# Shared up products moved into the routing, shared down products to the end, rows gathered eight tiles ahead

## The edit

All 32 shared up products stand ahead of the expert tiles: eight at the end of the attention as before, 24 among the routing steps, with the ranks after number 14 and the four list products after 18, 20, 22 and 24. Their order takes the half of groups 2 and 3 that uses the first shared weight buffer ahead of the second half of group 2, so that buffer is free after 24 of them. All 16 down products stand after the expert tiles and go through the S buffers in place of PB. The accumulating stores of the early shared results are gone; VectorE adds each shared result in SBUF. Rows are gathered eight tiles ahead in place of three, and results have eight buffers in place of two. At the end one semaphore covers the four gathers of a block, with three blocks of buffers (12 gathers) in place of eight gathers. The lists also get a third column set and a value `TOKS` with the place's number in it, of which `TOKI` keeps the row alone. Buffers are placed anew.

```diff
+NX = 8
+NY = 8
+NGB = 3
-NG_EARLY = 2
+NSUP = 32
+SUPK = list(range(20)) + list(range(24, 28)) + list(range(20, 24)) + list(range(28, 32))
+HALF0_DONE = 24
+RANK_AT = 14
+LIST_AT = {18: 0, 20: 1, 22: 2, 24: 3}
...
-            for k in range(8, 8 * NG_EARLY):
-                shared_up(k)
-            ranks()
-            for tt in range(4 * NG_EARLY - 4):
-                shared_down(tt)
-            for k in range(TOPK):
-                token_list(k)
-                shared_down(4 * NG_EARLY - 4 + k)
+            for n in range(8, NSUP):
+                shared_up(n)
+                if n == RANK_AT:
+                    ranks()
+                if n in LIST_AT:
+                    token_list(LIST_AT[n])
...
-            for g in range(NG_EARLY, 4):
-                for k in range(8 * g, 8 * g + 8):
-                    shared_up(k)
-                for tt in range(4 * g, 4 * g + 4):
-                    shared_down(tt)
+            for tt in range(NSLOT):
+                shared_down(tt)
...
             w.wait_ge(r_wix, 1)
+            w.wait_ge(pv_done, NJ)
             w.wait_ge(cv_done, 16 * NCV)
             weights13(0)
             weights13(1)
-            for tt in range(4 * NG_EARLY - 4):
-                zadd(tt)
-            w.wait_ge(l_ev, 2)
+            w.wait_ge(r_tok, 2)
             w.wait_ge(g_mm, NSLOT)
-            rows(0)
-            rows(1)
-            rows(2)
+            for i in range(NX):
+                rows(i)
+            w.wait_ge(r_done, 1)
             weights2(0)
             weights2(1)
-            w.wait_ge(r_done, 1)
+            w.wait_ge(s_h3, HALF0_DONE)
+            weights13(2)
             weights2(2)
+            w.wait_ge(s_h3, NSUP)
+            weights13(3)
             weights2(3)
-            for tt in range(4 * NG_EARLY - 4, 4 * NG_EARLY):
-                zadd(tt)
-            for h in range(2):
-                w.wait_ge(z_out[h], 16 * 2 * NG_EARLY)
-            weights13(2)
-            weights13(3)
-            for i in range(NTILE):
-                if i + 3 < NTILE:
-                    rows(i + 3)
-                if i + 4 < NTILE:
-                    weights13(i + 4)
+            for i in range(NTILE + 1):
+                if 1 <= i and i + NX - 1 < NTILE:
+                    rows(i + NX - 1)
                 if 1 <= i and i + 3 < NTILE:
-                    weights2(i + 3)
-            for h in range(2):
-                w.wait_ge(y_out[h], 16 * ((NTILE + 1 - h) // 2))
+                    weights13(i + 3)
+                if 2 <= i and i + 2 < NTILE:
+                    weights2(i + 2)
             w.wait_ge(h3_mm, NTILE)
-            for n in range(TOPK * NSLOT):
-                m, k = n // TOPK, n % TOPK
-                if n >= 8:
-                    w.wait_ge(fa_add, n_after(n - 8))
-                g.indirect_dma_start(gb(n), None, ys_d, ...).then_inc(gb_in[n % 8], 16)
+            for h in range(NY):
+                w.wait_ge(y_out[h], 16 * ((NTILE + NY - 1 - h) // NY))
+            for m in range(NSLOT):
+                w.wait_ge(fa_add, 5 * (m - NGB) + 5)
+                for k in range(TOPK):
+                    g.indirect_dma_start(gb(m)[:, k * D:(k + 1) * D], None, ys_d, ...).then_inc(gb_in[m % NGB], 16)
...
             adds = 0
+            for m in range(NSLOT):
+                w.wait_ge(fb_in[m % 4], 16 * (m // 4 + 1))
+                w.wait_ge(gb_in[m % NGB], 16 * TOPK * (m // NGB + 1))
+                for k in range(TOPK):
                     w.wait_ge(fa_add, adds)
+                    v.scalar_tensor_tensor(fa(m), gb(m)[:, k * D:(k + 1) * D], GW4[:, k * NSLOT + m:k * NSLOT + m + 1],
+                                           fa(m), ALU.mult, ALU.add).then_inc(fa_add, 1)
+                    adds += 1
+                w.wait_ge(fa_add, adds)
+                w.wait_ge(z_ev, m + 1)
+                v.tensor_tensor(fa(m), fa(m), ze(m), ALU.add).then_inc(fa_add, 1)
                 adds += 1
...
             def z_evac(tt):
+                w.wait_ge(s_y, tt + 1)
+                w.wait_ge(y_mm, 2 * NTILE)
+                w.wait_ge(fa_add, 5 * (tt - 8) + 5)
+                s.copy(ze(tt), sbuf_s(("sdown", tt))[:, :]).then_inc(z_ev, 1)
...
+            w.wait_ge(h3_mm, NTILE)
             for h in range(2):
                 w.wait_ge(x2_one[h], 16 * NSLOT // 2)
+            for m in range(NGB):
+                load(m)
+            for m in range(NSLOT):
+                w.wait_ge(fa_add, 5 * m + 5)
+                s.dma_start(out_d[m], fa(m)).then_inc(f_out[m % 4], 16)
+                if m + NGB < NSLOT:
+                    if m + NGB >= 4:
+                        w.wait_ge(f_out[(m + NGB) % 4], 16 * ((m + NGB) // 4))
+                    load(m + NGB)
```

More of the change, by code:

```diff
@@ L130, in tensor_order @@
             o.append(("sup", s - FILL0))
-    for k in range(8, 8 * NG_EARLY):
[L132 to L135, removed]
-    for k in range(TOPK):
-        o += [("list", k)] + early[len(early) - 4 + k: len(early) - 3 + k]
+    for n in range(8, NSUP):
+        o.append(("sup", n))
+        if n == RANK_AT:
+            o.append(("rank", 0))
+        if n in LIST_AT:
+            o.append(("list", LIST_AT[n]))
     o += [("xtp", 0), ("xtp", 1)]
@@ L145, in tensor_order @@
             o.append(("xtp", i + 2))
-    for g in range(NG_EARLY, 4):
-        o += [("sup", k) for k in range(8 * g, 8 * g + 8)] + [("sdown", t) for t in range(4 * g, 4 * g + 4)]
+    o += [("sdown", t) for t in range(NSLOT)]
     return o
 PE = tensor_order()
-S_USE = [x for x in PE if x[0] in ("q", "qk", "fov", "sup", "up")]
-P_USE = [x for x in PE if x[0] in ("pv", "sdown", "down")]
+S_USE = [x for x in PE if x[0] in ("q", "qk", "fov", "sup", "up", "sdown")]
+P_USE = [x for x in PE if x[0] in ("pv", "down")]
 T_USE = [x for x in PE if x[0] in ("pt", "owntp", "keytp", "ftp", "ghi", "glo", "glog", "rank", "xtp") or x == ("list", 0)]
@@ L158 @@
 T_AT = {x: n for n, x in enumerate(T_USE)}
-NS_UP = 32
 class Once:
@@ L257, in build_program @@
         POSI = at("POSI", o + 4288, TOPK * NSLOT, I32)
-        GW4 = at("GW4", o + 4544, TOPK * NSLOT, F32)
-        W13 = [at("W13_0", A_ACC, 8192, BF16), at("W13_1", A_ACC + 16 * KB, 8192, BF16),
-               at("W13_2", A_KV, 8192, BF16), at("W13_3", A_KV + 16 * KB, 8192, BF16)]
+        TOKS = at("TOKS", o + 4544, NTILE, I32)
+        GW4 = at("GW4", o + 4864, TOPK * NSLOT, F32)
+        W13 = [at(f"W13_{n}", A_KV + 16 * KB * n, 8192, BF16) for n in range(4)]
         W2 = [at("W2_0", A_OV, 4096, BF16), at("W2_1", A_OV + 8 * KB, 4096, BF16),
@@ L265, in build_program @@
         SHW2 = [at("SHW2_0", A_ACC + 32 * KB, 4096, BF16), at("SHW2_1", A_ACC + 40 * KB, 4096, BF16)]
-        APR = [at("APR0", A_ACC, 4096, BF16), at("APR1", A_ACC + 8 * KB, 4096, BF16),
-               at("APR2", A_KV + 16 * KB, 4096, BF16), at("APR3", A_KV + 24 * KB, 4096, BF16)]
-        ZB = at("ZB", A_ACC + 16 * KB, 2 * D, F32)
+        APR = [at(f"APR{g}", A_ACC + 8 * KB * g, 4096, BF16) for g in range(4)]
         SIL = at("SIL", A_P, 1024, F32)
         XT = at("XT", A_PT, 2048, BF16)
-        YS = at("YS", A_STG, 2 * D, F32)
-        AT = at("AT", A_STG + 8 * KB, 1024, BF16)
-        XIN = at("XIN", A_LANE, 3 * D, BF16)
+        YS = at("YS", A_Q, NY * D, F32)
+        AT = at("AT", A_STG + 10 * KB, 1024, BF16)
+        XIN = [at(f"XIN{n}", A_LANE + 2 * KB * n if n < 3 else A_STG + 2 * KB * (n - 3), D, BF16) for n in range(NX)]
         TABS = at("TABS", A_OV, NTAB, F32)
@@ L297, in build_program @@
         TOKF = at("TOKF", A_OV + 15232, 80, F32)
[L298 to L303, removed]
+        PADS = at("PADS", A_OV + 15552, 80, F32)
+        LA = at("LA", A_STG, 2 * 2048, BF16)
+        LB = at("LB", A_ACC + 48 * KB, 2 * 48 * NTILE, BF16)
+        PROD = at("PROD", A_LANE, 1280, F32)
+        GB = at("GB", A_KV, NGB * TOPK * D, F32)
+        FA = at("FA", A_KV + 48 * KB, 4 * D, F32)
         ZE = [at("ZE0", A_OV, 4 * D, F32), at("ZE1", A_ACC + 48 * KB, 4 * D, F32)]
@@ L387, in build_program @@
             sem("s_h1"), sem("s_h3"), sem("s_silu"), sem("s_mul"), sem("s_y"), sem("z_ev"))
-        z_out = [sem("z_out0"), sem("z_out1")]
         r_step, r_log, r_exp, r_sel, r_rank, r_rankev = (
             sem("r_step"), sem("r_log"), sem("r_exp"), sem("r_sel"), sem("r_rank"), sem("r_rankev"))
-        r_pos, r_wix, r_done = sem("r_pos"), sem("r_wix"), sem("r_done")
+        r_pos, r_wix, r_tok, r_done = sem("r_pos"), sem("r_wix"), sem("r_tok"), sem("r_done")
         l_ab, l_mm, l_ev = sem("l_ab"), sem("l_mm"), sem("l_ev")
-        x_in = [sem(f"x_in{i}") for i in range(3)]
+        x_in = [sem(f"x_in{i}") for i in range(NX)]
         w13_in = [sem(f"w13_in{i}") for i in range(4)]
@@ L398, in build_program @@
         y_mm, y_ev0, y_ev1 = sem("y_mm"), sem("y_ev0"), sem("y_ev1")
-        y_out = [sem("y_out0"), sem("y_out1")]
-        gb_in, fb_in, fb_out = [sem(f"gb_in{i}") for i in range(8)], [sem(f"fb_in{i}") for i in range(4)], [
```

(125 more changed lines are left out.)

120 lines of the change are left out of this document (46 added, 74 removed).

## The computation

```python
weights, indices = _gate(h, gate_w)      # 16 experts in 4 groups; best 2 groups, then best 4 experts
c = zeros((T, 16)).at[arange(T)[:, None], indices].add(weights)
a = silu(einsum('td,edi->tei', h, w1)) * einsum('td,edi->tei', h, w3)      # inner size 512
y = einsum('tei,eid,te->td', a, w2, c)
z = silu(h @ ws1) * (h @ ws3) @ ws2      # the shared expert, inner size 1024
out = x + y + z
```

## Baseline

| | before |
|---|---|
| time, median of 3 runs | 1734.41 us (1726.24 to 1734.56) |
| profiled execution, slowest core | span 1722.4 us (cores 1685.1 to 1722.4 us) |
| TensorE matmul busy | 1354.7 us (79%) |
| VectorE / ScalarE / GpSimd busy | 745.1 / 568.6 / 363.5 us |
| DMA moved by the core | 300.67 MB |
| chain that ended last | TensorE 54%, DMA 29%, VectorE 7% |
| of it: gathered rows `XIN` / stores `out<-FA` / stores `out<-ZB` | 11% / 7% / 3% |

### Profiler output for the unedited kernel

The page is one execution under the profiler, slowest core; times in us unless marked ns, Lnnn a source line. Parts: engine busy times, 40 slices in busy tenths (PEclk is TensorE's granted clock), DMA queues, the critical chain, the costliest instruction groups (busy, mean ns, idle before and its releaser), DMA issues.

```text
span 1722.4 us, 30544 instructions; the slowest of 8 cores (1685.1 to 1722.4 us)
## 1 busy us (share of the span) xinstructions
PE 1354.7 (79%) x11392; PEld 825.1 (48%) x11392; DVE 745.1 (43%) x1211; ACT 568.6 (33%) x957; POOL 363.5 (21%) x398
## 2 busy tenths in 40 slices
PE   3699959999999887958782258889889979878840
PEld 1344424544454444424331147677677768763310
DVE  4544316565656566534363212223233323325566
ACT  3656425546555565624310011111111111111210
POOL 1000000000000000000001224434344435415542
PEclk9899979999999989979896679999999999989985
DMA  7566897868878899663205666966976784868998
GB/s 164 138 117 127 145 86 144 151 147 147 184 126 200 137 210 203 127 158 89 57 1 147 127 172 191 258 173 203 258 217 207 185 233 156 225 168 268 326 320 293
DMA packets 139313, 300.67 MB, mean 175 GB/s; under 512 B 84192, under 2 KB 84704, under 8 KB 129568
## 3 DMA queue, kind: packets, MB, share of 16 engines
q0 software_dynamic: 49936, 175.19, 45.2%
q1 hardware_dynamic: 89232, 123.54, 26.3%
HBM read 533.22 MB, written 100.14 MB: 368 GB/s over the span
## 4 chain that ended last, share of the span: by engine, by line
PE 54%; DMA 29%; DVE 7%; issue 5%; ACT 2%; POOL 2%; SPq 0%; DVEq 0%; POOLq 0%; ACTq 0%
PE S L1238 13%; PE S L1352 12%; DMA XIN<-xr_d,TOKI 11%; PE PB L1254 10%; DMA out<-FA 7%; PE PB L1369 4%; PE T L1208 4%; PE S L1295 3%; DMA out<-ZB 3%; PE S L1220 3%; PE S L1266 3%; DMA STG<-x_seq 2%; DMA K<-V 2%; DMA out<-ACC 2%; PE PB L1309 1%
## 5 line engine op out<-in xcount | busy, mean ns | idle before, releaser
L1352 PE MATMUL S<-XT,W 128*128 128x128 bf16 x5056 | 311.8, 225 | 0.6 <-DVE XT L963 0.6
L1352 PEld LDWEIGHTS S<-XT,W 128*128 128x128 bf16 x5056 | 302.8, 101 | 1.0 <-issue 0.7
L1238 PE MATMUL S<-K,Q 128*128 128x512 bf16 x1088 | 256.2, 389 | 15.7 <-DVE ACC L780 11.7
L1254 PE MATMUL PB<-V,PTS 128*128 128x512 bf16 x1088 | 250.3, 383 | 4.8 <-DVE ACC L765 4.7
L1238 PEld LDWEIGHTS S<-K,Q 128*128 128x128 bf16 x1088 | 107.4, 100 | 150.8 <-issue 34.2
L983 DVE TENSOR_TENSOR AT<-SIL,S 128x512 bf16<-128x512 f32 x79 | 54.3, 687 | 250.8 <-PE S L1352 250.8
L1254 PEld LDWEIGHTS PB<-V,PTS 128*128 128x128 bf16 x1088 | 103.9, 99 | 119.7 <-issue 10.5
L1369 PE MATMUL PB<-W,AT 128*128 128x512 bf16 x632 | 149.3, 379 | 0.1
L1295 PE MATMUL S<-XF,SHW 128*128 128x512 bf16 x512 | 123.8, 403 | 24.1 <-DVE APR L808 20.2
L1090 ACT COPY PTS<-T 128x1024 bf16<-128x1024 bf16 (+1 forms) x72 | 69.3, 962 | 219.8 <-PE T L1208 219.7
L609 POOL DMA_INDIRECT W<-wb,WIX x79 | 78.3, 991 | 292.8 <-PE S L1352 205.2
(11 more groups left out here) (149 smaller groups left out, 1576.2 us busy)
## 6 DMA issues: line engine op xcount, KB each, us to landing
ys_d<-YS SPq DMA_DIRECT2D x79, 512.0 KB
STG<-x_seq SPq DMA_DIRECT2D x64, 512.0 KB, 6.0
wb<-w_img POOLq DMA_DIRECT2D x32, 1024.0 KB, 11.3
STG<-x_own SPq DMA_DIRECT2D x32, 512.0 KB, 6.2
out<-ACC POOLq DMA_DIRECT2D x16, 512.0 KB, 4.6
FA<-out SPq DMA_DIRECT2D x16, 512.0 KB, 8.3
out<-FA SPq DMA_DIRECT2D x16, 512.0 KB, 9.8
xr_d<-HI POOLq DMA_DIRECT2D x16, 256.0 KB, 2.7
```

The lines of the kernel that those rows point to most:

```text
L1238: i = t.matmul(sbuf_s(x)[:, bank * 512:(bank + 1) * 512], Q[:, d * NT + m * 128:d * NT + (m + 1) * 128], K[:, d * 1024 + bank * 512:d * 10 ...
L1254: i = t.matmul(PB[:, h * 512:(h + 1) * 512], PTS[:, lo:lo + 128], V[:, kt * D + h * 512:kt * D + (h + 1) * 512], start=(kt == 0), stop=(kt ...
L1352: ins = t.matmul(sbuf_s(x)[:, part * 512 + c * 128:part * 512 + (c + 1) * 128], W13[wi(i)][:, lo:lo + 128], two(XT, i, D)[:, d * 128:(d + ...
```

## Measured

The edit saved 5.3% of the run time.

The kernel takes 1639.10 us (median of 4 runs), where the kernel before takes 1734.49 us beside it: a ratio of 0.9472, with a 95% interval of 0.9411 to 0.9532. That is 95 us less, about 5%. Of each kernel one execution was profiled; its slowest core went from a span of 1722.4 us to 1639.5 us, and the median of the eight cores from 1700.0 to 1614.9 us.

The account below looks back on a forecast made before the run. It took TensorE's waits for accumulating stores and gathered rows, then DMA at the end, to bound the kernel: 1734 - 67 (earlier expert start) - 43 (tiles) - nothing (end) = 1624 us, range 1595 to 1664.

Parts of the forecast that it names:

- The start of the expert tiles: Routing, from 889.5 us: without the accumulating stores the experts begin near 957 us in place of 1023.9 us, 67 us earlier.
- the sixteen late up products fill the routing: Routing: sixteen up products moved from the end, 56.5 us for 256 matmuls, occupy TensorE where it mostly waited.
- The tiles: Expert tiles: rows gathered eight ahead get back most of TensorE's idle time; 43 us counted.
- the burst of weights: Expert tiles: weights come in bursts and the same bytes go in less time, so only 43 us was counted.
- the 465 us of busy time: Expert tiles: the 79 tiles at TensorE's mid-stage busy time need about 465 us, where they took some 532 us.
- The end: Last 160 us: DMA-limited, same bytes, about 50 MB, 157 us at 321 GB/s; no gain counted.
- The other way that was named: Tiles and end: weight fetches and stores hold TensorE like rows (gain 0), end waits for downs, 66 us; about 1737 us; slower 0.02.

## Afterwards

### Why the time fell by 95 us, and where the prediction was off

**The main cause.** Before the change, small transfers on which TensorE depended stood behind weight fetches among GpSimd's DMAs, in two places, and the change took both out. First, of the eight stores of early shared results four were issued behind the first weight fetches; TensorE stood still 71.4 us in the routing (core 5) for their two buffers. With these stores alone left out, the kernel before took 1680.39 us in place of 1721.40 beside it (ratio 0.9715). Second, the expert tiles' row gathers, issued only three tiles ahead, came late among later weight fetches, and TensorE waited 71.4 us for them in the tiles (median of the cores; that both numbers are 71.4 is chance). With the gathers alone put back to three ahead, the changed kernel took 1682.97 us in place of 1639.10; with three ahead and no weight fetches in the tiles the wait for rows was 10.8 us. With stage medians the two add up: leaving the stores out shortens routing and tiles together from 752.7 to 710.6 us, 42 us, and eight tiles of lead from 711.6 to 663.9 us, 48 us.

**The start of the expert tiles, forecast 67 us earlier: the cause was half right, the size and one step wrong.** The prediction took the tiles to begin before at 1023.9 us, the first row turn that the chain of waits lists, and after at about 957 us. Before, the first turn was at 999.0 us; at 1023.9 the fourth tile got its rows. So 25 us of the tiles, of which TensorE waited 13.8 us, were booked as routing, and of the 77.8 us of waits for rows on that core 64.0 us lay after 1023.9 us, where the prediction had about 55. After, the first turn on the same core was at 961.4 us, 4 us from the forecast: the start before was what was misdated. From first up product to first down product of a tile the median core went from 212.9 to 175.1 us, 38 us. The step that "the sixteen late up products fill the routing" also brought nothing that can be seen: the kernel before without its stores, with those products still at the end, reached its last expert tile as soon (710.6 us after the first up product) as the changed kernel with rows three ahead (711.6 us). The ups were free at the end too, where the DMA engines were 98% busy.

**The tiles, forecast 43 us shorter: right in mechanism, a little low.** They became 51 us shorter, from 539.8 to 488.8 us. The row wait is wholly gone, and the burst of weights that the prediction held back for came true: TensorE waits 26.3 us for weights on the median core, 47.1 us on the slowest. Waits for weights were hidden behind the waits for rows: they were 0.0 before, and 0.0 again in the changed kernel with rows three ahead. Not all of the 51 us is waiting. On core 5 TensorE was busy 478.4 us of the tiles before, at a mean granted clock of 0.95, and 466.8 us after, at 0.99, with the same number of matmuls. With no weight fetches in the tiles and rows three ahead, the tiles took 461.7 us, close to the 465 us of busy time that the prediction had worked out, so some 27 us remain there.

**The end, forecast unchanged: nearly right.** From the last down product to the end it went from 162.9 to 167.0 us. The DMA engines are 98% busy at 320 GB/s in its middle, the same as before, and 93% over the whole of it on the slowest core in both, while TensorE was busy 61 us where it had been 90 us; neither the sixteen down products there nor the ups that left show in the time. The chain went another way all the same: before, 73.5% of the end's chain were stores of finished blocks, which the next loads waited for; after, 46.0% were gathers and 24.0% VectorE's sums. The four kernels with the old end took 162.9 to 168.0 us for it and the four with the new one 165.7 to 167.0, so the 4 us are no more than kernels with one and the same end differ; none of the changes at the end was tried alone.

**The sum.** 67 + 43 = 110 us were forecast, 1624 us; the stages give 38 + 51 - 4 = 85 us, which is also the fall of the median core's span, and the median times of the slowest core fell by 95 us, to 1639.1 us, within the range of 1595 to 1664 us. That the total came within 15 us of the forecast is in part luck: the start was 29 us too high, the tiles 8 us too low and the end 4 us, 25 us in all on the median core, and the slowest core happened to fall 10 us more than the median one. The other way that was named, that weight fetches hold TensorE as long as the rows did, happened for about a third of it, 26.3 against 71.4 us.

**The queue.** Two runs show that it is the place among GpSimd's DMAs and not the kind of transfer. With the eight stores made plain, in the same place, the two behind fetches still took 15.24 and 25.03 us and the kernel's ratio to before was 0.9955. With them plain and issued by SyncE, TensorE's wait for their buffers was 2.5 us and the kernel took 1680.05 and 1693.36 us. That run frees the stores from two things at once. GpSimd had issued the first only at 918.00 us, since a fetch that stands ahead of it in the program waited for its table, while SyncE issued it at 899.44 us; and a store issued beside a fetch landed in 5.9 us where those behind fetches had taken 16.23 and 25.72 us. By the timelines the first is worth about 25 us of TensorE's standstill and the second about 28 us, an estimate; no run takes one away alone. The Trainium skill, DMA: Bandwidth & Descriptors, section Two DMAs through the same engine are not ordered, states that descriptors within one queue of a DMA engine start in order; the stores behind the fetches agree, with 16.23 us against 6.78 us for one that had none in front. The same page, section Issuing engines are not separate DMA queues, says that starting transfers from several engines only saves the sequencer's issue time. Here the measurement decides otherwise for a short transfer that something waits on: the move to SyncE saved some 40 us of the kernel, while issuing a plain store took 0.56 us on GpSimd and 0.33 us on SyncE. That page's section Queues, rings and completion order, by which a DMA engine takes turns between its queues packet by packet, fits the 5.9 us.

### What to carry to other kernels

Look for small transfers that an engine waits on and that share a queue with large fetches: issue them far enough ahead (here eight tiles, not three), issue them from another engine, or do without them (SyncE's stores here were plain ones, without the addition, so that run shows the cost and is not a finished kernel). Look at the instructions ahead of them as well: a store can't be issued while its engine waits for something else. Date the start of a stage by the first instruction of its kind on the core, not by the first one in the chain of waits, since the chain skips those that were in time. Moving TensorE work into its idle time brought nothing here, where the place that it left was bound by DMA; and when one wait is removed, the next one behind it in the same piece of work, here weights behind rows in a tile, shows only then.

### What was not expected of the hardware

A store of 512 KB took 6.78 us with no large transfer before it in GpSimd's queue, 16.23 us behind two weight fetches and 25.72 us behind four and three row gathers; that these were accumulating stores added nothing that could be measured (15.24 and 25.03 us when plain). Plain stores from SyncE landed in 5.9 us at 921.90 us and in 5.01 us at 937.72 us, although the DMA engines were 94% and 93% busy meanwhile:

```profile
921.90:927.80 5.90, 2.69 (x18) 2.38 (x19) 5.69 (x5) 0.00 (x0) 1.40 (x2) 0.64 0.94 322
...
937.72:942.73 5.01, 1.87 (x16) 1.60 (x16) 1.11 (x2) 0.00 (x0) 3.95 (x4) 0.79 0.93 262
```

And with two result buffers in place of eight VectorE waited 26.8 us for stores of results, which cost nothing that shows in the time: 1635.20 us, against 1639.10 us with eight.
